# A decoder layer with a routed feed-forward: the copies that clear its row table use packets of 4 rows instead of a third of a block

## The edit

The source of the copy, an inline constant of 128 empty rows, shrinks to 4 rows. Its first dimension is then broadcast twice: over the 15 parts of the table, as before, and over the 32 groups of 4 rows in a block of 128. A copy is still one DMA of the same 1935 KB to the same place, with the same semaphore and at the same point of the order. The contiguous piece that it names on both sides is now 4 x 258 x 4 = 4128 bytes, where it was 132096 bytes, which the trace shows as packets of 44 KB.

```diff
+EMPTY_ROWS = 4
...
-    empty_row = np.zeros((P, ROW), np.float32)
-    empty_row[:, D + 1:] = np.full((P, 1), OUT_OF_RANGE, np.int32).view(np.float32)
+    empty_row = np.zeros((EMPTY_ROWS, ROW), np.float32)
+    empty_row[:, D + 1:] = np.full((EMPTY_ROWS, 1), OUT_OF_RANGE, np.int32).view(np.float32)
     c_empty = const("c_empty", empty_row)
...
                 def empty(j):
-                    chunk = rows.rearrange("(e j r) w -> e j (r w)", e=NE + 1, r=P)[:, j, :]
-                    act.dma_start(chunk, c_empty.rearrange("(o r) w -> o (r w)", o=1).broadcast_to([NE + 1, P * ROW])).then_inc(emptied[j // 2], 16)
+                    chunk = rows.rearrange("(e j k r) w -> e j k (r w)", e=NE + 1, k=P // EMPTY_ROWS, r=EMPTY_ROWS)[:, j, :, :]
+                    act.dma_start(chunk, c_empty.rearrange("(o k r) w -> o k (r w)", o=1, k=1).broadcast_to([NE + 1, P // EMPTY_ROWS, EMPTY_ROWS * ROW])).then_inc(emptied[j // 2], 16)
```

## The program it belongs to

```python
x = _layernorm(x + self_attention(x))             # B=16, T=100, D=256, 16 heads of 16
x = _layernorm(x + cross_attention(x, ctx_1024))  # 361 rows of context, causal and length mask
# feed-forward: one of 14 experts for each row
logits = x @ router_w
assignments = jnp.argmax(logits, axis=-1)
weights = softmax(logits) at assignments
hid = gelu(x @ w1[expert] + b1[expert])           # 256 -> 512
moe_out = (hid @ w2[expert] + b2[expert]) * weights
x = _layernorm(x + moe_out)
```

## Baseline

| | before |
|---|---|
| median of 3 runs | 497.67 us (495.64 to 499.61) |
| profiled execution | 499.01 us, span 497.0 us |
| mean granted TensorE clock | 0.979 |
| PE busy | 459.0 us, 92% of the span |
| DVE / ACT / POOL busy | 341.9 / 308.1 / 216.1 us |
| DMA moved | 69.32 MB in 43548 packets |
| clearing copies | 13 issues of 1935.0 KB, 9.0 us each from issue to landing |

### Its profile

One profiled execution on the slowest core, in us unless ns is written; L12 is line 12 of the kernel. 1 busy time (PEld: TensorE's weight loads), 2 busy tenths in 40 slices (PEclk: granted clock), 3 DMA queues, 4 the chain that ended last, 5 costly groups with the idle time before them and its releaser, 6 DMA issues.

```text
span 497.0 us, 12735 instructions
## 1 busy us (share of the span) xinstructions
PE 459.0 (92%) x4467; PEld 397.1 (80%) x4467; DVE 341.9 (69%) x967; ACT 308.1 (62%) x1407; POOL 216.1 (43%) x300
## 2 busy tenths in 40 slices
PE   5798999999999999999999999999989799899991
PEld 3586778878888888788888888888888688799980
DVE  2899888867788668965785987855636446566553
ACT  3469487787778677868378775776634655333330
POOL 2457553753444527353335346444231424254442
PEclk9899999999999999999999999999989889999997
DMA  6762144451511407451414141511030892799900
GB/s 188 173 178 59 50 178 171 172 184 37 179 56 72 133 22 245 146 195 47 174 53 178 34 161 40 192 27 36 18 123 23 247 348 80 221 375 374 344 30 18
DMA packets 43548, 69.32 MB, mean 139 GB/s; under 512 B 12289, under 2 KB 33782, under 8 KB 42765
## 3 DMA queue, kind: packets, MB, share of 16 engines
q1 hardware_dynamic: 40084, 39.30, 25.6%
q10 hardware_dynamic: 930, 25.83, 14.1%
q0 software_dynamic: 2464, 3.31, 2.1%
HBM read 58.57 MB, written 29.77 MB: 178 GB/s over the span
## 4 chain that ended last, share of the span: by engine, by line
PE 71%; DVE 12%; DMA 8%; ACT 3%; issue 3%; ACTq 1%; SPq 1%; POOL 1%; DVEq 0%; POOLq 0%
PE bank L1430 25%; PE bank L1515 8%; PE bank L1658 7%; PE bank L1853 5%; PE bank L1842 5%; PE bank L1687 4%; PE bank L1647 4%; DMA vX<-v_tile 4%; PE bank L1679 2%; PE bank L1474 2%; PE bank L1624 2%; ACT probs L1105 2%; DMA expert_rows<-y,place_i 1%; PE bank L1642 1%; DVE neg_max L1242 1%
## 5 line engine op out<-in xcount | busy, mean ns | idle before, releaser
L1105 ACT ACTIVATE probs<-bank,neg_max 100x100 f32<-100x100 f32 x512 | 170.1, 370 | 20.2 <-DVE neg_max L1242 16.1
L997 POOL TENSOR_TENSOR probs<-probs,row_inv 100x400 f32<-100x400 f32 x128 | 111.9, 889 | 149.7 <-DVE row_inv L1247 149.6
L1105 ACT ACTIVATION_READ_ACCUMULATOR probs<-bank,neg_max 100x1 f32 x512 | 118.7, 232 | 0.0
L1242 DVE TENSOR_REDUCE neg_max<-bank 100x4 f32<-100x400 f32 x128 | 68.9, 563 | 11.4 <-PE bank L1647 6.2
L1658 PE MATMUL bank<-ident,probs 100*100 100x100 f32 x512 | 67.0, 253 | 1.9 <-ACT probsT L1114 1.2
L1658 PEld LDWEIGHTS bank<-ident,probs 100*100 100x100 f32 x512 | 50.4, 129 | 12.9 <-issue 5.2
L1254 DVE COPY probsT<-bank 100x400 f32<-100x400 f32 x66 | 37.4, 566 | 18.4 <-PE bank L1658 17.6
L1515 PE MATMUL bank<-yT,W_Q 128*128 128x250 f32 (+1 forms) x224 | 48.8, 363 | 0.7 <-DVE vS L1227 0.4
L1430 PE MATMUL bank<-cT_h,W_K 128*128 128x250 f32 (+1 forms) x224 | 44.8, 287 | 2.5 <-DVE cT_l L1178 1.4
L1114 ACT COPY probsT<-bank 100x400 f32<-100x400 f32 x62 | 31.2, 502 | 24.0 <-PE bank L1658 22.1
L1430 PE MATMUL bank<-W_O,oX_h 128*125 128x256 f32 (+1 forms) x224 | 42.7, 291 | 1.4 <-ACT v_tile L1084 1.4
(11 more groups left out here) (195 smaller groups left out, 966.6 us busy)
## 6 DMA issues: line engine op xcount, KB each, us to landing
expert_rows<-c_empty ACTq DMA_DIRECT2D x13, 1935.0 KB, 9.0
w<-in_L_ffn_w_dram SPq DMA_DIRECT2D x36, 512.0 KB, 9.4
vX<-v_tile SPq DMA_DIRECT2D x14, 200.0 KB
vX<-v_tile SPq DMA_DIRECT2D x12, 150.0 KB
xs<-in_x_dram SPq DMA_DIRECT2D x12, 125.0 KB
vX<-v_tile SPq DMA_DIRECT2D x12, 100.0 KB
kX<-in_L_xattn_WK_dram SPq DMA_DIRECT2D x2, 512.0 KB, 5.6
qX<-in_L_xattn_WV_dram SPq DMA_DIRECT2D x2, 512.0 KB, 6.2
```

The source lines that it names most:

```text
L997: probs_ready.mark(pool.tensor_tensor(v, v, r, ALU.mult), step)
L1105: i = act.activation(probs[:, k % SLOTS, w], sc_bank[p % 2 * 2 + u][0:T, w], ACT.Exp, bias=neg_max[:, k % SLOTS, h:h + 1], accum_out=row_s ...
L1242: max_ready.mark(dve.tensor_reduce(neg_max[:, k % SLOTS, :], src, AX_X, ALU.max, negate=True), step)
```

## On the chip

Slower: a run takes 1.8% more time than it did.

| | before | after |
|---|---|---|
| median | 496.65 us (495.13 to 499.61, 4 runs) | 506.03 us (505.64 to 507.03, 4 runs) |
| profiled execution, span | 499.01 us, 497.0 us | 505.64 us, 503.6 us |
| PE busy | 459.0 us | 460.4 us |
| clearing copy, issue to landing | 9.0 us | 12.2 us |
| move of values at 103 us before, 108 us after | 5.71 us | 8.23 us |

The kernel is slower: ratio 1.0185, interval 1.0131 to 1.0238, about 9 us. No order of instructions changed and no engine does more work, so the loss is in transfers, waits and the clock.

What follows compares the result with a forecast made beforehand. The prediction took TensorE, not DMA, to bound the kernel while the copies run. From 497.7 us it took 1.3 us for earlier moves and added 0.4 us for issue, about 496.8 us, range 493.5 to 500.0 us (8 in 10).

Steps and rivals of the forecast that it cites:

- TensorE bounds the kernel: Over 62.6 to about 323 us TensorE, not DMA, bounds; busy all 5.00 us from 98 to 103 us.
- the copies have no direct successor on the path: Clearing copies: the first scatter that needs them comes long after, so they can only cost neighbours on the 16 DMA engines.
- only the moves behind them matter: Moves of values to batches, for which ScalarE waits twice (6.2 us) and VectorE once (1.5 us).
- the two places named: ScalarE's shorter wait, 1.9 us at 109 us, and VectorE's, 1.5 us at 324 us, where the move should land sooner.
- The third wait: ScalarE's longest wait for a move of values, 4.3 us, after the last copy; forecast to stay.
- Smaller packets let such a move slip in between: Where a copy is in flight, a move of values should land about 2 us sooner; true of two of three waits.
- The sum: Whole kernel: 497.7 - 1.3 + 0.4, about 496.8 us.
- TensorE loses at most its idle time just behind the wait: At the waits at 109 and 324 us TensorE lost at most 0.3 and 1.0 us, so the gain is about 1 us.
- The issue grows by 0.1 to 0.3 us: ScalarE's queue: each of 13 issues, 0.86 us before, grows by no more than this with 480 pieces, mostly hidden beside TensorE.
- in the bad case to 2 us: ScalarE's queue: the issue grows with the number of pieces to some 2 us each, 13 x 1.1 = 14 us.
- The strongest way to the slower side: Longer issues on ScalarE hold up the exponentials; a third of 14 us reaches the end, giving 502 us.

Runs made afterwards that it cites:

- The constant with gaps: Against the kernel before: 4128-byte pieces, each of 32 groups of 4 rows reading its own rows, 256 bytes apart in the constant; 497.42 us, ratio 0.9985.
- a shared 33 KB: The change with a constant of 32 rows instead of 4, pieces of 33024 bytes, against the kernel before; 499.4 us, ratio 1.0028.

## Afterwards

### Why the prediction was wrong

The main cause: the change made every clearing copy slower, because all its packets now read the same 4128 bytes of device memory. A copy landed 12.2 us after its issue instead of 9.0. With packets of the same size and number that read 32 separate places, a copy took 9.1 us and the kernel 497.42 us, ratio 0.9985 to the kernel before. The longer copies reach the end of the kernel at two places only, where a move of cross-attention's values is queued right behind a copy: with the changed form for these two copies alone the kernel took 507.21 us (ratio 1.0236), with it for the other eleven 498.38 us (1.0036), and with these two left out of the changed kernel 496.25 us (0.9988).

The prediction, 496.8 us, took the change for a small gain. Point by point:

- TensorE bounds the kernel, the copies have no direct successor on the path, only the moves behind them matter: right, and the two places named, with moves issued at 103 and 319 us in the kernel before, are the two that made the difference. The third wait, after the last copy, stayed as it was, 4.3 us before and 4.1 us after.
- Smaller packets let such a move slip in between, so that it lands about 2 us sooner: this step failed. The move landed 8.23 us after its issue, where it was 5.71. In the 6.2 us behind the issue 309 packets of the copy were seen and none of the move, and with small packets that read separate places it took 5.70 us, no less than with packets of 44 KB. With packets of either size it landed within 0.3 us of the copy ahead of it (115.9 and 115.6 us after, 108.9 and 108.7 us before).
- The sum put the copy's own time at no change, without a reason: that a copy of the same bytes could take longer was left out. It took 100.7 us of the 16 DMA engines over the kernel instead of 70.1. The bytes, the destination and the number of issues were the same; the prediction looked at the packets' size, and not at where they read.
- TensorE loses at most its idle time just behind the wait, 0.3 and 1.0 us: this is what it was idle in the kernel before, and it bounds only what could be won. In the other direction the same waits had little slack left. 2.5 us more of waiting became 4.1 us of delay at the first place, as TensorE was then idle for 2.6 of 3.8 us and soon after ran at half its clock for 3.4 us. At the second place 2.1 us more became 2.1 us, and the clock stayed at 1.00 behind an idle time of 3.1 us. The Trainium skill, page "TensorE: Matmul & The Clock Gate", section "Part 1: The HAM clock gate (the "warmup" mystery)", ties the engine's clock to its recent activity; the trace agrees at the first place, where the clock fell behind the idle time, and shows no fall at the second.
- The issue grows by 0.1 to 0.3 us, in the bad case to 2 us: no. It took 0.862 us with 480 pieces, where it took 0.861 us with one piece for each of the 15 parts. The strongest way to the slower side was named wrongly, and the other one, a longer copy, not at all.

What isn't explained by the copies: the profiled execution after was 4.4 us behind before its first copy. Six further kernels that differ only in these copies issued the first of them at 63.2 to 66.0 us (62.6 before, 67.0 after). It goes with the mean granted clock of the first 60 us: 0.97 in the kernel before, 0.94 in the four with a start of 63.2 to 64.0 us, and 0.91 in the two with 66.0 us and in the kernel after. Two kernels with the same constants, one with the changed form for two copies only and one with it for the other eleven, started at 63.6 and 66.0 us. So single executions spread at the start of this kernel, and no part of the change's effect can be read from it. By the medians the change costs 9.4 us; the two places account for 4.1 + 2.1 = 6.2 us in the one execution traced, and for 5.5 + 4.2 = 9.7 us in the one with two small copies, where the clock fell behind both. How much of the 9.4 us falls to the clock in a usual run is known only roughly, as only one was traced. The mean granted clock was 0.970 to 0.977 in the four runs of the kernel after, 0.972 on average, and 0.979 in the median of 25 runs of the kernel before. A us at half the clock takes 0.5 us from the mean's sum, so by an estimate from these figures that is 2 x 0.007 x 504, about 7 us more at half the clock, which costs at most half of it, 3.5 us. Also open is what part of the memory makes a shared source slow. The constant with gaps has a pitch of 4384 bytes and other addresses, and smaller steps between a shared 4 KB and a shared 33 KB, whose copies took 9.4 us, weren't tried.

### What to carry to other kernels

A copy that repeats a small block of device memory isn't cheaper to read for being small: let its packets read different addresses, or a source of tens of KB, and look at the time from issue to landing before shrinking a constant. To get a short transfer through beside a long one, don't count on smaller packets; issue the long one where nothing that is waited for follows within its landing time. In this kernel eleven slower copies at such places cost 0.4% (interval 0.0 to 0.7%). And where an engine that sets the end already waits for a transfer, each further us of that transfer can cost its full length, and more if the clock falls after the idle time: here 2.1 us more cost 2.1 us, and 2.5 us more cost 4.1 us.

### What was not expected of the hardware

- Reading one 4128-byte source with all packets cost 37% more DMA time than reading 32 such places (100.7 against 73.6 us of 16 engines, the same 6585 packets on the queue and the same 25.83 MB).
- Packets of 4128 bytes were nearly as good as packets of 44 KB when their source was spread: 73.6 against 70.1 us of 16 engines, 9.1 against 9.0 us to landing. The Trainium skill, page "DMA: Bandwidth & Descriptors", section "Latency and other measured facts", tells of DMA rates that fall by half with the pitch of the rows in device memory and come back with padding. That is another pattern than a shared source. Both say that the rate can depend on the addresses as well as on the bytes; no run here shows the effect of a pitch by itself.
- Two sides that run on without a gap were joined into packets of 44 KB although the DMA named 4128-byte pieces (930 packets on the queue instead of 6585). A gap in the source keeps them apart.
